# Four PSUM banks for the second layer's outputs, and one bank shared by the strips' sums and the sums by node

## What was changed

Layer 2 gets four banks: 2 and 3 for even turns, 5 and 6 for odd ones, and `relu2` is doubled likewise. Layer 2 of turn i then waits for `h2_ready` of turn i-2. The strips' sums of every turn lie in columns 0 to 128 of bank 4 and the sums by node in columns 256 to 351 of the same bank. New waits go with that: the strips of turn i wait for the copy of turn i-1 (`d_ready`) and for the addition of turn i-2 (`acc_done`); the copy of turn i waits for the sums by node of turn i-1 (`l2_done`); the addition of turn i waits for the copy of turn i+1. On ACT the copy of the strips now comes ahead of layer 1's relu, and on DVE the picking of nodes comes ahead of the addition.

```diff
-        relu2 = sb("relu2", [P, 2, GE])
+        relu2 = sb("relu2", [P, 2, 2, GE])
...
+        def z2_bank(j, g):
+            return 2 + 3 * (j % 2) + g
...
-                def second_relu(i, g):
+                def second_relu(i, j, g):
                     act.wait_ge(s2_done[g], i + 1)
-                    act.activation(relu2[:, g, :], ps[:, 2 + g, :], ACT.Relu, scale=1.0 - SLOPE).then_inc(relu2_ready, 1)
+                    act.activation(relu2[:, j % 2, g, :], ps[:, z2_bank(j, g), :], ACT.Relu, scale=1.0 - SLOPE)\
+                        .then_inc(relu2_ready, 1)
 
                 def take_strips(i, j, has):
                     act.wait_ge(s3_done, STRIPS * (i + 1))
+                    if has(4):
+
+                        act.wait_ge(l2_done, i)
                     if has(5):
                         act.wait_ge(cnt_done, i - 1)
-                    act.activation(d_sb[:, j % 2, 0:W], ps[:, 4 + j % 2, 0:W], ACT.Copy).then_inc(d_ready, 1)
+                    act.activation(d_sb[:, j % 2, 0:W], ps[:, 4, 0:W], ACT.Copy).then_inc(d_ready, 1)
...
-                        second_relu(s - 2, 0)
-                        second_relu(s - 2, 1)
+                        second_relu(s - 2, (j - 2) % BODY, 0)
+                        second_relu(s - 2, (j - 2) % BODY, 1)
+                    if has(3):
+                        take_strips(s - 3, (j - 3) % BODY, has)
                     if has(0):
                         first_relu(s, j)
-                    if has(3):
-                        take_strips(s - 3, (j - 3) % BODY, has)
...
-                    leaky_sum(h2[:, j % 2, GT * g:GT * (g + 1), 0:D], ps[:, 2 + g, :].rearrange("p (t f) -> p t f", t=GT),
-                              relu2[:, g, :].rearrange("p (t f) -> p t f", t=GT)).then_inc(h2_ready, 1)
+                    leaky_sum(h2[:, j % 2, GT * g:GT * (g + 1), 0:D], ps[:, z2_bank(j, g), :].rearrange("p (t f) -> p t f", t=GT),
+                              relu2[:, j % 2, g, :].rearrange("p (t f) -> p t f", t=GT)).then_inc(h2_ready, 1)
...
                     dve.wait_ge(l2_done, i + 1)
+                    if has(3):
+
+                        dve.wait_ge(d_ready, i + 2)
                     if has(5):
                         dve.wait_ge(acc_done, i)
                     dst = accT[:, bass.ds(at, TW)]
-                    dve.tensor_tensor(dst, ps[:, 6, 0:TW], dst, ALU.add).then_inc(acc_done, 1)
+                    dve.tensor_tensor(dst, ps[:, 4, BY_NODE:BY_NODE + TW], dst, ALU.add).then_inc(acc_done, 1)
...
                         second_leaky(s - 2, (j - 2) % BODY, 1)
+                    if has(3):
+                        pick_nodes(s - 3, (j - 3) % BODY, has)
                     if has(4):
                         add_turn(s - 4, has)
-                    if has(3):
-                        pick_nodes(s - 3, (j - 3) % BODY, has)
...
-                        if has(3):
-                            pe.wait_ge(h2_ready, 2 * i - 1 + g)
+                        if has(4):
+                            pe.wait_ge(h2_ready, 2 * i - 3 + g)
                         for t in range(GT):
-                            pe.matmul(ps[:, 2 + g, t * P:(t + 1) * P], h1[:, j % 2, g, t * P:(t + 1) * P],
+                            pe.matmul(ps[:, z2_bank(j, g), t * P:(t + 1) * P], h1[:, j % 2, g, t * P:(t + 1) * P],
                                       w2t[:, :], start=t == 0, stop=False, skip_group_check=True)
                     for t in range(GT):
                         e0 = j % 2 * GE + t * P
                         for g in range(2):
-                            last = pe.matmul(ps[:, 2 + g, t * P:(t + 1) * P], a54[part(g), j // 2, e0:e0 + P],
+                            last = pe.matmul(ps[:, z2_bank(j, g), t * P:(t + 1) * P], a54[part(g), j // 2, e0:e0 + P],
...
                     pe.wait_ge(h2_ready, 2 * i + 2)
+                    if has(4):
+                        pe.wait_ge(d_ready, i)
                     if has(5):
-                        pe.wait_ge(d_ready, i - 1)
+                        pe.wait_ge(acc_done, i - 1)
                     for n in range(TT // STRIPS):
                         for c in range(STRIPS):
                             t = c * (TT // STRIPS) + n
-                            last = pe.matmul(ps[c * SW:(c + 1) * SW, 4 + j % 2, 0:W], onehot[:, j % 2, t, :],
+                            last = pe.matmul(ps[c * SW:(c + 1) * SW, 4, 0:W], onehot[:, j % 2, t, :],
...
                     pe.wait_ge(pick_ready, i + 1)
-                    if has(5):
+                    if not has(3):
+
                         pe.wait_ge(acc_done, i)
-                    pe.matmul(ps[:, 6, 0:TW], d_sb[:, j % 2, 0:D], oh2[:, j % 2, :], start=True, stop=True)\
+                    pe.matmul(ps[:, 4, BY_NODE:BY_NODE + TW], d_sb[:, j % 2, 0:D], oh2[:, j % 2, :], start=True, stop=True)\
```

More of the change, by code:

```diff
@@ L234, in gnn_kernel @@
         out_stored = [sem(f"out_stored{n}") for n in range(2)]
+        BY_NODE = 256
+        def z2_bank(j, g):
+            return 2 + 3 * (j % 2) + g
         N_WEIGHTS, N_LATE = 5, 14
@@ L404, in first_relu @@
                     act.activation(h1[:, j % 2, :, :], ps[:, 0:2, :], ACT.Relu, scale=1.0 - SLOPE).then_inc(h1_ready, 1)
-                def second_relu(i, g):
+                def second_relu(i, j, g):
                     act.wait_ge(s2_done[g], i + 1)
-                    act.activation(relu2[:, g, :], ps[:, 2 + g, :], ACT.Relu, scale=1.0 - SLOPE).then_inc(relu2_ready, 1)
+                    act.activation(relu2[:, j % 2, g, :], ps[:, z2_bank(j, g), :], ACT.Relu, scale=1.0 - SLOPE)\
+                        .then_inc(relu2_ready, 1)
                 def take_strips(i, j, has):
                     act.wait_ge(s3_done, STRIPS * (i + 1))
+                    if has(4):
+                        act.wait_ge(l2_done, i)
                     if has(5):
                         act.wait_ge(cnt_done, i - 1)
-                    act.activation(d_sb[:, j % 2, 0:W], ps[:, 4 + j % 2, 0:W], ACT.Copy).then_inc(d_ready, 1)
+                    act.activation(d_sb[:, j % 2, 0:W], ps[:, 4, 0:W], ACT.Copy).then_inc(d_ready, 1)
                 def act_edge_step(s, j, has):
                     if not isinstance(s, int):
-                        for value in (s - 1, 2 * s + 2, STRIPS * (s - 2), s - 4):
+                        for value in (s - 1, STRIPS * (s - 2), s - 3, s - 4, 2 * s + 2):
                             act.compute_val(value)
                     if has(2):
-                        second_relu(s - 2, 0)
-                        second_relu(s - 2, 1)
+                        second_relu(s - 2, (j - 2) % BODY, 0)
+                        second_relu(s - 2, (j - 2) % BODY, 1)
+                    if has(3):
+                        take_strips(s - 3, (j - 3) % BODY, has)
                     if has(0):
                         first_relu(s, j)
-                    if has(3):
-                        take_strips(s - 3, (j - 3) % BODY, has)
                 edge_steps(act, act_edge_step)
@@ L433, in _ @@
                     act.wait_ge(g_s2_done, t + 2)
-                    act.activation(relu2[:, 0, 0:P], ps[:, 1, 0:P], ACT.Relu, scale=1.0 - SLOPE).then_inc(g_relu2_ready, 1)
+                    act.activation(relu2[:, 0, 0, 0:P], ps[:, 1, 0:P], ACT.Relu, scale=1.0 - SLOPE).then_inc(g_relu2_ready, 1)
             act.wait_ge(late_in, 16 * N_LATE)
@@ L704, in _ @@
                     dve.wait_ge(g_relu2_ready, t + 1)
-                    leaky_sum(h2[:, 0, 0, 0:D], ps[:, 1, 0:P], relu2[:, 0, 0:P]).then_inc(g_h2_ready, 1)
+                    leaky_sum(h2[:, 0, 0, 0:D], ps[:, 1, 0:P], relu2[:, 0, 0, 0:P]).then_inc(g_h2_ready, 1)
                     dve.tensor_scalar(g_ohp[:, :], iota[:, 0:P], g_dstf[:, 0, bass.ds(t, 1)], None, ALU.is_equal)
@@ L883, in pe_edge_step @@
                     if not isinstance(s, int):
-                        for value in (s - 1, 2 * s - 5, 2 * s - 4, s, s - 2, s - 4, s - 3):
+                        for value in (s - 1, 2 * s - 7, 2 * s - 6, s, s - 2, 2 * s - 4, s - 3, s - 4):
                             pe.compute_val(value)
```

## The program it belongs to

```python
h = leaky(edge_attr @ Wm1.T + bm1)          # 5 -> 128, slope 0.01
h = leaky(h @ Wm2.T + bm2)                  # 128 -> 128
msg = h @ Wm3.T + bm3
aggr = segment_sum(msg, dst, num_segments=6250)
cat = concatenate([x, aggr]); nrm = layernorm(cat) * ln_g + ln_b
u = leaky(nrm @ Wu1.T + bu1); u = leaky(u @ Wu2.T + bu2)
out = layernorm(x + u @ Wu3.T + bu3)
```

## Where the time went without the edit

| what | value |
|---|---|
| time, median of 3 | 582.15 us (581.88 to 583.33) |
| the profiled execution: its time, its span | 581.74 us, 579.5 us |
| PE busy | 515.2 us, 89% |
| weight loads (PEld) busy | 377.0 us, 65% |
| DVE busy | 378.7 us, 65% |
| ACT busy | 332.2 us, 57% |
| GpSimd (POOL) busy | 128.1 us, 22% |
| mean granted TensorE clock | 0.986 |
| chain that ended last, largest shares | PE 51%, DVE 21%, ACT 16% |

### Its profile

One profiled execution on the slowest core, in us unless ns is written; L12 is line 12 of the kernel. 1 busy time (PEld: TensorE's weight loads), 2 busy tenths in 40 slices (PEclk: granted clock), 3 DMA queues, 4 the chain that ended last, 5 costly groups with the idle time before them and its releaser, 6 DMA issues.

```text
span 579.5 us, 15573 instructions
## 1 busy us (share of the span) xinstructions
PE 515.2 (89%) x5282; PEld 377.0 (65%) x5282; DVE 378.7 (65%) x1123; ACT 332.2 (57%) x636; POOL 128.1 (22%) x196
## 2 busy tenths in 40 slices
PE   0499999999999999999999999999879999999983
PEld 0277777777777777777777777777655555555541
DVE  4557666667676666666676666666676776676653
ACT  0355665555655556655556555556427778778852
POOL 5622020202020202011020200000014445354531
PEclk9999999999999999999999999999969999999998
DMA  3614330303031303030303021212000001001001
GB/s 113 204 45 131 118 91 23 99 31 105 31 105 31 105 31 105 30 97 24 105 31 105 31 92 63 70 33 74 0 2 6 19 20 36 20 19 38 18 18 37
DMA packets 41081, 34.10 MB, mean 59 GB/s; under 512 B 3647, under 2 KB 39291, under 8 KB 41059
## 3 DMA queue, kind: packets, MB, share of 16 engines
q1 hardware_dynamic: 40203, 33.56, 19.1%
q10 hardware_dynamic: 856, 0.27, 0.2%
HBM read 19.11 MB, written 14.71 MB: 58 GB/s over the span
## 4 chain that ended last, share of the span: by engine, by line
PE 51%; DVE 21%; ACT 16%; issue 5%; POOL 4%; DMA 3%; DVEq 0%; SPq 0%; POOLq 0%
PE ps L849 37%; DVE h L643 12%; ACT relu L408 11%; PE ps L854 6%; PE ps L957 4%; PE ps L945 3%; POOL yrstd L566 3%; ACT o_sb L482 2%; DVE u L640 2%; ACT nrm L460 1%; DVE ybn L773 1%; ACT z L453 1%; DVE bn L730 1%; DVE y L767 1%; DMA gdst<-in_dst_g 1%
## 5 line engine op out<-in xcount | busy, mean ns | idle before, releaser
L849 PE MATMUL ps<-w2t,h 128*128 128x128 f32 x1664 | 214.9, 283 | 22.6 <-DVE h L643 22.6
L849 PEld LDWEIGHTS ps<-w2t,h 128*128 128x128 f32 x1664 | 195.2, 193 | 40.7 <-DVE h L643 35.3
L643 DVE SCALAR_TENSOR_TENSOR h<-ps,relu 128x512 f32<-128x512 f32 x208 | 134.1, 687 | 120.2 <-ACT relu L408 120.2
L408 ACT ACTIVATE relu<-ps 128x512 f32<-128x512 f32 x208 | 112.9, 595 | 171.4 <-PE ps L854 171.4
L404 ACT ACTIVATE h<-ps 128x1024 f32<-128x1024 f32 x104 | 107.3, 1032 | 2.6 <-PE ps L840 2.6
L524 POOL TENSOR_TENSOR ea_part<-ea_sb,zero_pc 128x384 bf16<-128x384 f32 x13 | 15.8, 1216 | 256.0 <-DMA ea_sb<-in_ea 256.0
L867 PE MATMUL ps<-h,onehot 128*32 128x129 f32 x1664 | 67.6, 279 | 1.1 <-issue 1.1
L867 PEld LDWEIGHTS ps<-h,onehot 128*32 128x32 f32 x1664 | 39.5, 109 | 28.1 <-issue 27.6
L840 PE MATMUL ps<-a,w 54*128 54x512 bf16 x208 | 40.2, 383 | 14.2 <-DMA a<-parts_dram 13.1
L640 DVE SCALAR_TENSOR_TENSOR u<-z 107x512 f32<-107x512 f32 (+3 forms) x52 | 35.3, 696 | 24.3 <-ACT z L453 22.9
L877 PE MATMUL ps<-oh,d_sb 128*128 128x96 f32 x208 | 48.0, 312 | 1.3 <-DVE cq L665 1.1
(11 more groups left out here) (80 smaller groups left out, 524.9 us busy)
## 6 DMA issues: line engine op xcount, KB each, us to landing
parts_dram<-ea_part SPq DMA_DIRECT2D x39, 288.0 KB, 3.1
a<-parts_dram SPq DMA_DIRECT2D x104, 108.0 KB
out<-o_sb SPq DMA_DIRECT2D x11, 256.0 KB, 2.3
ea_sb<-in_ea SPq DMA_DIRECT2D x13, 192.0 KB, 3.3
gdst<-in_dst_g SPq DMA_DIRECT2D x1, 416.0 KB
dst_sb<-in_dst_t SPq DMA_DIRECT2D x1, 416.0 KB, 5.3
wu<-in_wu1t SPq DMA_DIRECT2D x1, 214.0 KB
base_b<-base_dram SPq DMA_DIRECT2D x1, 208.0 KB, 3.1
```

Source lines behind the costliest of these rows:

```text
L408: act.activation(relu2[:, g, :], ps[:, 2 + g, :], ACT.Relu, scale=1.0 - SLOPE).then_inc(relu2_ready, 1)
L643: return dve.scalar_tensor_tensor(out=out_, in0=z, scalar=SLOPE, in1=relu, op0=ALU.mult, op1=ALU.add)
L849: pe.matmul(ps[:, 2 + g, t * P:(t + 1) * P], h1[:, j % 2, g, t * P:(t + 1) * P], w2t[:, :], start=t == 0, stop=False, skip_group_check=True)
```

## Expected

A ring over three engines was taken to set 3.80 us a turn; without it PE's work would, at about 3.60. At most little over 104 x 0.20 = 21 us gained: 582 - 20 = 562 us, range 557 to 571.

## On the chip

Run time went down by 5.6%.

The kernel after the change takes 549.18 us (548.35 to 550.44, 4 runs), the one before 582.02 us in the same comparison: ratio 0.9435, 95% interval 0.9421 to 0.9448. That is 32.8 us less. The profiled spans are 579.5 and 546.3 us.

A forecast was written before the change was run, and what follows sets the result against it.

The forecast's parts named there:

- a ring over PE, ACT and DVE: In the 104 turns: layer 2, ACT's relu, DVE's leaky relu, then the next layer 2 on the same bank; 3.80 us a turn.
- PE's own work becomes the pace: In the 104 turns with four banks: the leaky relu leaves the chain and PE's work sets about 3.60 us a turn.
- about 0.2 us a turn: PE's idle time ahead of layer 2, 21.5 us in the stage, all released by the leaky relu; taken as the gain.
- layer 1's relu, behind the copy, still comes in time: On ACT, behind the 0.30 us copy: relu ends at some 208.4 instead of 208.01; layer 1 needs it at about 209.6.
- the addition has 0.5 us to spare: On DVE, behind three short operations: the addition ends near 209.2, ahead of the next strips at about 209.7.
- the way to a slower time: Shared bank: GpSimd slows DVE, PE waits 0.3 us a turn at the strips, about 592 us; slower by over 0.3%: 0.05.
- its lower end, 557 us: Lower bound of the forecast time for the whole kernel, whose range of 557 to 571 us was given 8 times in 10.

## Afterwards

### Why the prediction had the direction right and the size wrong

The main cause of the measured outcome: layer 2 of a turn no longer waits for the leaky relu of the turn before. With that wait alone put back, and all else of the change kept, the kernel took 582.6 us against 549.2 us with the change and 581.5 us before. The change replaces a ring over PE, ACT and DVE (3.80 us a turn) by PE's own stream (3.41 us a turn).

- **That PE's own work becomes the pace: right.** The chain of waits after the change holds only PE's products over a turn. With three more independent products a turn (0.52 us of stream) in the changed kernel the turn went from 3.41 to 3.95 us and the time to 596.0 us.
- **The size of the gain, "about 0.2 us a turn", hence 3.60 us a turn, at most little over 21 us and 562 us: wrong, and this is the step that failed.** The idle time of PE was taken for the time that its stream (its products in their order, one behind the other) had to spare. That idle time is counted from the modelled end of the turn's last product, a count over 49 columns shown as 0.19 us long. But the next product needs only its start behind it: after the change layer 2 starts 0.02 us after that product's start, where it started 0.39 us after it before. So the term was 0.37 us a turn and not 0.20; the turns shrank by 3.79 - 3.41 = 0.38 us, and 102 turns x 0.38 = 39 us before any new wait. The Trainium skill, "TensorE: Matmul & The Clock Gate", in "Part 2: What happens when you issue a matmul", says that the gap between back-to-back products is set by their columns, since the drain of one overlaps the next; this trace agrees, with 0.02 us behind a product of 49 columns shown as 0.19 us. It doesn't hold of every gap here: behind the same product, other products that were added for a test started only after 0.12 us.
- **The profile before showed the larger number in two places.** Layer 2's first product started 0.39 us after the start of the product ahead of it, and the weight loads of layer 2 were idle 38.6 us in 103 turns, 0.37 us each, nearly all put down to the leaky relu. A direct test says the same: three extra products a turn, which take 0.52 us of stream, cost the kernel before only 15.5 us in 100 turns, so 0.37 us of them were free. With 0.20 us free they would have cost 32 us.
- **That layer 1's relu, behind the copy, still comes in time: right.** It was forecast to end 1.0 us after layer 2's start and ended 1.42 us after it in the turn shown, but layer 1 starts 2.20 us after it. No wait of layer 1 for it shows in the turns; the only one, 1.1 us, is at the start of the stage and was there before.
- **That the addition has 0.5 us to spare: right in ordinary turns (0.67 us in the turn shown), wrong in nine turns.** There GpSimd splits a piece of edges, two picking operations on VectorE (they make one-hot matrices of the nodes) stretch from about 0.3 us to 1.0 and 0.9 us, and the addition, which the change put behind them, comes late; PE shows 5.4 us of waiting, and the nine turns are 6.3 us longer in all. The prediction named just this as the way to a slower time, but priced it in all 104 turns; it came in too few to turn the sign. With the addition put back ahead of the picking, the kernel took 542.7 us, about 6 us less than the change as made (549.2 us in another comparison, in which the kernel before took 0.5 us more). That is 581.5 - 542.7 = 38.8 us below the kernel before in the same comparison, about 102 x 0.38 us.
- **Why the measured time lay below the range:** its lower end, 557 us, was set by PE's idle of 0.20 us with a few microseconds more. With 0.37 us in its place the sum gives 582 - 39 = 543 us without new waits and, with the 6.3 us that these cost, 549 us. That sum is made after the result: the trace before shows the gap of 0.39 us, but not that only 0.02 us of it would remain.

### What to carry to other kernels

When a wait is taken off a TensorE stream, price the gain by the gap from the start of the product ahead of the wait to the start of the one behind it (0.39 us here), less what will remain of it (0.02 us here, seen only afterwards), and not by the idle time of the products, whose shown ends hold latency that the next product doesn't wait for. The idle time of the weight loads behind the wait gave the right number here, but it isn't a safe measure: with three more products a turn the weight loads stood idle 0.21 us a turn, put down to the leaky relu, both with the wait and without it, and taking it away was worth 1.0 us (597.0 to 596.0). When buffers are merged to free others, look at which operations the new waits put behind one another, and check the turns in which another engine is busy, not only the quiet ones: here one order on VectorE held back about 6 of 39 us.

### What the runs showed of the hardware that was not expected

While GpSimd split a piece of edges in the kernel after, VectorE's two slow picking operations ended 0.05 to 0.07 us after the GpSimd operation that had started ahead of each: the one of 1.01 us at 213.45, GpSimd's at 213.38; the one of 0.90 us at 214.46, GpSimd's at 214.41. The one between them started at 213.37, as one GpSimd operation ended, and took 0.27 us. The leaky relu, which reads PSUM and SBUF, took its usual 1.29 us for a pair beside GpSimd. No run took GpSimd's work away, so that it slows these operations rests on these ends, and on the stretch from 300 to 370 us, in which GpSimd is idle and the first picking operation takes 0.26 us on average. The Trainium skill, "SBUF — State Buffer", in "SBUF: two separate sides", says that VectorE in its two-port modes and GpSimd exclude each other for a whole instruction on a shared pair of ports; the ends in this trace agree with an exclusive wait, but no run here shows which mode these operations ran in.

In test kernels, three added bf16 products of 256 columns over 54 rows cost 0.52 us of stream a turn behind the counts, where 0.32 us was reckoned: 0.12 us passed between the start of the count's product and the first of them, and the three held layer 2 back by another 0.42 to 0.43 us. Why they take more than reckoned stays open.
